# Pacing of the indirect gathers in an eight-core embedding-and-interaction tower: an idle step ahead of each from the sixth on, and other warm-up counts

### Which function is being tuned?

```python
e = jnp.stack([tbl_0[ids[:, 0]], ..., tbl_39[ids[:, 39]]], axis=1)    # 2048 x 40 x 32
vi, vj = e[:, _I_IDX, :], e[:, _J_IDX, :]                             # the 780 pairs i < j
z = jnp.einsum('bke,kef,bkf->bk', vi, W, vj)                          # W: 780 x 32 x 32
h = jnp.concatenate([z, dense_ctx], axis=1)                           # 2048 x 796
h = jnp.maximum(h @ W_top1 + b_top1, 0.0)                             # 512
h = jnp.maximum(h @ W_top2 + b_top2, 0.0)                             # 256
y = h @ W_top3
```

### Which lines change?

The sixth to tenth gathers no longer wait for lookups; each has an idle step of its own, so there are 43 idle steps in place of 38. The warm-up matmuls of TensorE become four ahead of the spreading of the ids (three before) and one behind it (three before).

```diff
-WARM_UPS = (3, 3)
+WARM_UPS = (4, 1)
...
 FREE_GATHERS = 5
-PACED_BY_LOOKUPS = 10
+PACED_BY_LOOKUPS = 5
 IDLE_SLOTS = 10
 IDLE_COLUMNS = 160
```

### Where does the old version spend its time?

The page is one execution under the profiler, slowest core; times in us unless marked ns, Lnnn a source line. Parts: engine busy times, 40 slices in busy tenths (PEclk is TensorE's granted clock), DMA queues, the critical chain, the costliest instruction groups (busy, mean ns, idle before and its releaser), DMA issues.

```text
span 114.9 us, 2806 instructions; the slowest of 8 cores (112.9 to 114.9 us)
## 1 busy us (share of the span) xinstructions
PE 101.7 (89%) x1064; PEld 54.0 (47%) x1064; DVE 83.9 (73%) x97; ACT 37.3 (32%) x55; POOL 75.9 (66%) x99
## 2 busy tenths in 40 slices
PE   2799992999979992999998999999889999899991
PEld 2466670555544440445443554444335655445860
DVE  3249999099998996186988878788889887763510
ACT  2249991970479980111112110101021112001510
POOL 1377455889898988988898898889889522200000
PEclk9999999589999999999999999999999999999999
DMA  0699997100108999997101100100010000000000
GB/s 13 90 289 197 286 303 245 26 14 11 14 9 260 169 282 281 283 321 236 19 11 17 12 6 11 17 6 11 11 17 6 0 0 6 0 0 0 0 6 0
DMA packets 4908, 10.01 MB, mean 87 GB/s; under 512 B 1804, under 2 KB 2716, under 8 KB 4768
## 3 DMA queue, kind: packets, MB, share of 16 engines
q1 hardware_dynamic: 3184, 9.02, 27.4%
q0 software_dynamic: 1536, 0.79, 5.1%
q10 hardware_dynamic: 176, 0.03, 0.1%
HBM read 9.83 MB, written 0.00 MB: 86 GB/s over the span
## 4 chain that ended last, share of the span: by engine, by line
PE 62%; issue 13%; ACT 11%; DVE 7%; DMA 3%; another core or an unknown queue 2%; ACTq 0%; DVEq 0%; SPq 0%
PE t_ps L734 19%; PE z_ps L753 11%; PE aux_ps L776 9%; ACT onehot L554 7%; PE z_ps L759 5%; DVE prod L648 5%; PE aux_ps L707 4%; PE t_ps L730 4%; PE t_ps L847 3%; DMA first_ids_sb<-in_first_ids 3%; ACT onehot L560 3%; PE t_ps L783 3%; PE t_ps L795 2%; PE aux_ps L783 1%
## 5 line engine op out<-in xcount | busy, mean ns | idle before, releaser
L648 DVE TENSOR_TENSOR prod<-t_ps,et 128x1024 f32<-128x1024 f32 x50 | 58.9, 1220 | 16.8 <-PE t_ps L734 16.2
L511 POOL DMA_INDIRECT rows<-in_tables,row_of x48 | 48.9, 1018 | 15.0 <-issue 7.1
L734 PE MATMUL t_ps<-et,w 32*128 32x256 f32 x360 | 27.0, 409 | 1.7 <-DVE prod L648 1.0
L734 PEld LDWEIGHTS t_ps<-et,w 32*128 32x128 f32 x360 | 16.5, 186 | 12.8 <-issue 12.5
L509 POOL TENSOR_TENSOR idle_to<-idle 128x160 f32<-128x160 f32 x38 | 20.8, 547 | 0.7
L624 DVE TENSOR_SCALAR onehot<-hot_ids_sb,numbers_sb 128x1024 f32<-128x1024 int16 (+1 forms) x25 | 18.1, 783 | 0.2 <-DVE hot_ids_sb L667 0.2
L707 PE MATMUL aux_ps<-onehot,hot_rows 128*32 128x256 f32 x212 | 15.0, 389 | 2.7 <-issue 2.1
L753 PE MATMUL z_ps<-prod,pick_sb 128*32 128x512 f32 x128 | 17.3, 603 | 0.0
L554 ACT ACTIVATE onehot<-hot_ids_sb,numbers_sb 128x1024 f32<-128x1024 int16 x11 | 12.5, 1138 | 0.6 <-ACT z L574 0.6
L707 PEld LDWEIGHTS aux_ps<-onehot,hot_rows 128*32 128x32 f32 x212 | 7.7, 112 | 10.3 <-issue 7.0
L776 PE MATMUL aux_ps<-z,w_sb 128*128 128x256 f32 x40 | 12.4, 415 | 0.0
(11 more groups left out here) (45 smaller groups left out, 53.4 us busy)
## 6 DMA issues: line engine op xcount, KB each, us to landing
w_sb<-in_w SPq DMA_DIRECT2D x1, 1536.0 KB
hot_rows<-in_hot SPq DMA_DIRECT2D x2, 640.0 KB
hot_rows<-in_hot SPq DMA_DIRECT2D x2, 512.0 KB
rows<-in_tables,row_of POOLq DMA_INDIRECT x48
w<-in_pairs SPq DMA_DIRECT2D x1, 704.0 KB
w<-in_pairs SPq DMA_DIRECT2D x2, 320.0 KB
w<-in_pairs SPq DMA_DIRECT2D x1, 576.0 KB
hot_ids_sb<-in_hot_ids SPq DMA_DIRECT2D x2, 256.0 KB
```

The source lines that it names most:

```text
L511: nc.gpsimd.indirect_dma_start(rows[:, c, j, :], None, x["tables"], bass.IndirectOffsetOnAxis(ap=row_of[:, c, j:j + 1], axis=0),).then_inc ...
L648: nc.vector.tensor_tensor(prod[:, g % PROD_SLOTS].rearrange("p (b h) n -> p b (h n)", h=size), t_ps[g % T_SLOTS][:, :, :].rearrange("p b ( ...
L734: last = nc.tensor.matmul(to, w[from_, at, :], et[from_, chunk[1], :], start=True, stop=True, tile_position=(n * DIM, 0))
```

### What were the times without the change?

| | |
|---|---|
| time, three runs | 116.52, 116.9, 117.98 us (median 116.9) |
| the profiled execution's own time | 116.78 us |
| its span, slowest of 8 cores | 114.9 us |
| spans of cores 0 to 7 | 114.9, 114.8, 114.8, 113.5, 113.1, 112.9, 113.0, 114.8 us |
| mean granted clock of cores 0 to 7 | 0.985, 0.985, 0.985, 1.000, 0.997, 1.000, 1.000, 0.985 |
| busy, core 0: TensorE matmul, VectorE, GpSimd, ScalarE | 101.7, 83.9, 75.9, 37.3 us |
| L511, the gathers, core 0 | 48, mean 1018 ns |
| L509, the idle steps, core 0 | 38, mean 547 ns |
| L624, one-hot compares on VectorE, core 0 | 25, mean 783 ns |

### What happened to the run time?

Change in run time: +0.61%.

The changed kernel takes 117.75 us (median of 20 executions) beside 117.18 us for the kernel before (20 executions): ratio 1.0061, 95% interval 1.0035 to 1.0088. The ratio leaves out slow executions, those in which one die ran longer at a lower clock or the time was over 1.5% above the fastest. The change is slower by a little over half a per cent, where 0.4 us less was forecast.

What follows compares the result with a forecast made beforehand. GpSimd's string of gathers and idle steps was taken as the bound on most cores. Removed waits, five added idle steps with half surcharges and fewer warm-ups summed to 116.9 less about 0.4: 116.5 us, range 115.2 to 118.0.

Steps and rivals of the forecast that it cites:

- The gathers bound the end: GpSimd's string of gathers and idle steps is the bound on most cores; 25.8 us follow core 5's last transpose start.
- The price of the five rounds: Five GpSimd rounds of 0.54 + 0.16 + 0.96 us, about 1 us more with half the surcharges; core 5 stays.
- The part behind the eleventh gather: Unchanged from the eleventh gather on, so each microsecond by which that gather moves should move the end.
- The gain of the two late cores: Cores 0 and 1 gain over 1 us; core 1's eleventh gather, before surcharges, near 20.1 in place of 22.47 us.
- The clock: The slowest core also lost 1.7 to 1.9 us to a clock drop; nothing seen removes drops for all eight cores.
- The warm-ups: Two fewer start lookups about 1.7 us earlier, but one-hots pace them: at most 0.5 us, off the gathers' path.
- Idle steps against compares: Beside VectorE's compares an idle step took 0.88 us and a gather 1.24: full surcharges of 0.34 and 0.28 us.

Runs made afterwards that it cites:

- five more gathers free: Kernel before with warm-ups 4 and 1, and the sixth to tenth gather without wait and without idle step: 126.5 us.

### Why the direction was wrong though the time lay in the range

**The main cause.** The idle steps in place of the waits for lookups put the last gather later on most cores, and the last gather sets the end. On cores at the full clock (mean granted clock of at least 0.995) the end is the start of the last gather plus 28.3 us, in all kernels here, as long as VectorE waits for that gather:

| kernel, core | last gather starts | span | difference |
|---|---|---|---|
| before, 5 | 84.61 | 112.9 | 28.3 |
| changed, 5 | 85.51 | 113.7 | 28.2 |
| changed, 2 | 86.73 | 115.1 | 28.4 |
| idle pacing with the old warm-ups, 0 | 86.48 | 114.7 | 28.2 |
| first five idle steps halved, 0 | 85.41 | 113.7 | 28.3 |
| five more gathers free, 0 | 82.44 | 110.7 | 28.3 |
| late idle steps halved, 5 | 83.39 | 111.8 | 28.4 |

The new pacing puts the last gather at 85.5 us or later on every core, where six of eight had it at 84.6 to 85.1 us. With the idle pacing alone and the old warm-ups the ratio was 1.0042 (interval 0.9996 to 1.0088, so the time by itself is not clear of noise), its last gathers were as late as the changed kernel's, and full-clock cores went from 112.2 to 113.8 us on one die and from 113.8 to 114.0 us on the other. With the idle steps from the twenty-first on halved, and nothing else changed, the four cores of one die ended 1.9 us earlier, at 112.0 us.

**A second part, from the warm-ups.** The time of an execution stands above the span of its longest core. With three and three warm-ups, in the kernel before and with the idle pacing alone, this excess was 1.88 to 2.04 us in all 58 executions that list their cores. With four and one it was 1.89 to 3.10 us, and over 2.15 us in 41 of 74, with idle steps ahead of the sixth to tenth gather and without them. In the changed kernel beside the kernel before on one chip it made 0.40 us of the 0.78 us between the means; the longest span made the other 0.38 us. What fills this time is not shown, since it lies outside the profiled spans; that the warm-ups bring it rests on all the kernels with either pair of counts and not on a mechanism.

**The gathers bound the end: right.** The prediction read the bound from the wait of 2.30 us ahead of the last transpose. On core 5 the eleventh gather went from 20.62 to 21.45 us and the span from 112.9 to 113.7.

**The price of the five rounds: mis-sized, and this is the step that failed.** The prediction had a plain round (idle step, issue and gather) of 1.66 us and added half of the surcharges beside compares, 0.34 us on the idle step and 0.28 us on the gather, as "about 1 us" over five rounds, so that core 5 would stay where it was. Half of 0.62 us, five times, is 1.55 us. With that its own sum gives about 21.2 us for the eleventh gather of core 5, some 0.6 us later than the 20.62 before: a loss on that core, and by the same sum on the others that had started near 20.7. The rounds measured 1.95 us: five times 0.29 is 1.4 us, all of it on the gathers (1.23 us each in place of 0.96) and on each round, since VectorE compares without a pause in that stretch. So the halving came close in size, by luck, as the share was another one than assumed, and the sum was added up too low. The fifth gather of core 5 also ended at 10.98 us in place of 10.60, which is scatter: the mean over the eight cores is 10.81 us before and 10.84 after. 10.98 + 5 x 1.95 + 0.71 for the next idle step gives 21.44, and 21.45 was measured.

**The part behind the eleventh gather: not unchanged.** The prediction let each microsecond at the eleventh gather move the end. From there to the last gather cores 1, 2, 6 and 7 took 64.7 us in the changed kernel, where all cores had taken 63.9 to 64.4 us; the longer rounds lie between the eleventh and the twenty-third gather, where the later compares run, and from there on each is 1.67 us as before. On core 1 the eleventh gather came 1.49 us earlier and the last only 0.71; on core 2 it came 1.25 us later and the last 1.87. In the mean of the eight cores the last gather is 0.62 us later, 0.35 from the rounds ahead of the eleventh and 0.27 from those behind it.

**The gain of the two late cores: right in kind, too much in weight.** The eleventh gather came earlier on both, by 1.49 us on core 1 as forecast, but by only 0.40 us on core 0, and at the last gather 0.71 and 0.24 us were left. The time is that of the slowest of eight, and the prediction took its sum from the cores that happened to be late in one profile. Over many executions the lateness belongs to a die: with gathers behind lookups, full-clock cores had 112.2 and 113.8 us on the two dies of one chip, and 114.3 and 113.0 us on another. Idle steps wait for no lookup, so both dies come out at about 114 us. The early die loses 0.9 to 1.6 us, which the slowest core mostly hides; the late die moves by 0.3 us or less. The latest of the full-clock cores of an execution ended on average 0.44 us later with the idle pacing alone than in the kernel before on the same chip (114.67 beside 114.23 us), and 0.38 us later in the changed kernel on the other chip (114.92 beside 114.54).

**The clock: wrong in one half.** The prediction saw nothing that takes the clock drops away. They became rarer: 13 of 136 cores had a mean clock under 0.99 in the changed kernel, and 2 of 80 on another chip beside 30 of 104 of the kernel before; with the idle pacing alone it was 2 of 48 beside 48 of 176. Why they are rarer stays open; it goes with whole idle steps ahead of the sixth to tenth gather, since with these five halved it was 21 of 56 again. Nor did each drop cost the 1.7 to 1.9 us that were read for it. On cores 2 and 7 of the kernel before it lay at 88 to 94 us, behind the last gather, and they ended 29.9 us after it in place of 28.3. On core 1 it lay at 20 to 26 us and added nothing behind the last gather: 86.43 us for that gather and 28.4 us more are its 114.8 us.

**The warm-ups: right within the spans, wrong outside them.** They were said to stay off the gathers' path and to gain at most 0.5 us. On core 5 the lookups did start earlier, at 8.98 us in place of 10.52, and then waited for the one-hots; with the pacing and the warm-ups together the first set of pairs started at 21.34 us in place of 18.81. Alone they gave 1.0117 in six executions on one chip and 0.9999 in nine on another, with spans of full-clock cores at most 0.4 us longer and mostly shorter. The excess of the time over the longest span, for which the prediction had no term, grew in both, from 1.94 to 2.48 us and from 1.95 to 2.20 us.

**The time in the range.** That 117.75 us lies between 115.2 and 118.0 bears out no step: the 117.18 us of the kernel before lie there too.

**Idle steps against compares: foreseen in the wrong place.** The prediction let the idle step pay 0.34 us beside a compare. In these rounds it paid nothing (0.54 us), and the compare paid 0.62 us, once for each idle step in the stretch; the first 13 compares took 11.83 in place of 8.71 us. That did not reach the end, because VectorE had 2.30 us of waiting at the last transpose, and 2.12 us were still there after the change (the waits at all transposes of core 5 were 4.7 us before, so it was the earlier ones that went). Halving the first idle steps gave VectorE 2.5 us back, and the core ended at 113.6 in place of 113.7 us.

The Trainium skill, "SBUF — State Buffer", section "Who interferes with whom", says that GpSimd and VectorE share one pair of ports, that a tensor_scalar can run in a mode that takes it whole, and that the one that is second is blocked until the other is done. The trace agrees that an idle step and a compare exclude one another: 0.62 us lost beside an idle step of 0.54. Which of the two waits can't be read from the starts in the profile: the compare's record starts about 0.25 us ahead of the idle step's in both kernels, and with 160 columns the compare was held, with 80 the idle step.

### What carries over to other kernels?

When a string of small DMAs on GpSimd sets the end, price a filler or a gather by the rows of the stretch into which it moves, beside the same neighbour on VectorE, and not by the mean: here a round cost 1.95 us beside compares and 1.67 us elsewhere. Before forecasting the slowest of eight cores, look at all of them for who waits at the end, and don't take a late core of one profile for the one that counts. Look also at what the time has over the longest span: here 0.40 us of 0.78 between the means lay there, where no trace of a core shows them. A wait on real progress can be cheap pacing: it let the fast die run ahead, where fixed idle steps brought both near the pace of the slow one.

### What was not expected of the hardware?

- A shorter filler took longer: 80 columns 0.79 us beside compares and 0.37 us alone, 160 columns 0.54 us beside compares. The round grew from 1.95 to 2.19 us when the filler was halved.
- With gathers that follow one another faster, TensorE broke up on some cores. At a gather each 1.33 us (five without a pause) TensorE of core 5 had matmuls of one lookup apart by up to 1.04 us, its first set of pairs came at 30.18 us in place of 21.34 in the changed kernel, and the kernel took 126.5 us; at 1.50 us from the twenty-sixth gather on it took 136.1 us, with single gaps of 6.11 us. Each time it struck cores of one die, four or three of them, while the other die ran at its best (110.7 and 112.0 us). What is held back there was not measured; the profile has no releaser for these gaps.
- The die on which lookups come late was cores 4 to 7 on one chip and cores 0 to 3 on another. It is the die that broke up on either chip when gathers came faster. In the profiles of all kernels here, waits of TensorE for which the profile has no releaser stand on cores of one die at most, and it is always this one: 1.1 to 2.7 us a core on cores 0 to 3 of the kernel before and 2.3 to 3.2 us in the changed kernel, none on cores 4 to 7 of either. So the idle steps did not take these waits away; the gathers only no longer follow them. Why one die has them is not shown.
- With the warm-up matmuls at 4 and 1 in place of 3 and 3, what the time has over the longest span went from 1.9 to 2.0 us in 58 executions to 1.9 to 3.1 us in 74, with the same first and last instructions in the trace.
